# Silu on ScalarE with one product on VectorE for three of four row groups, and new engine orders, in a transformer block

### What is the reference?

```python
# x: (16, 512, 128) float32; 16 heads of width 64; inner width 352
def fp4_quant_dequant(x):                      # blocks of 16 along the last axis
    scale = jnp.maximum(jnp.max(jnp.abs(xb), axis=-1, keepdims=True) / 6.0, 1e-12)
    idx = jnp.searchsorted(_MID, jnp.abs(xb / scale))
    return (_GRID[idx] * jnp.sign(xb / scale) * scale).reshape(shape)

x = x + attention(layernorm(x))                # causal, with biases on q, k, v and the output
n = layernorm(x)
gate = fp4_linear(n, w_gate)                   # both operands through fp4_quant_dequant
y    = fp4_linear(n, w_up)
h    = jax.nn.silu(gate) * y
x = x + fp4_linear(h, w_down)
```

### What does the change do?

In row groups 1, 2 and 3, ScalarE evaluates `Silu` of the gate product straight into `th`, and VectorE multiplies that by the up product in one pass (`swiglu`). Group 0 keeps the old form: `Tanh` of half the gate, then (tanh + 1) * gate, then half of that times up. The gate's bank is now free after ScalarE's pass in the three groups. The first `silu` also waits until all exponentials are done. All orders are laid out anew: projections, scores, moves and inversions of attention stand elsewhere, the gate and up products of group 1 stand behind the last output projection, and the filler of the last part shrinks from 83 transposes to 38.

```diff
+    SILU_FROM = 1
...
-                nc.tensor.matmul(take_bank("gate", k, gate_taken, k + 1)[:, 0:NI], xqT[:, j, :], wgT[:, :], start=True,
+                nc.tensor.matmul(take_bank("gate", k, tanh_done if fu >= SILU_FROM else gate_taken, k + 1)[:, 0:NI], xqT[:, j, :], wgT[:, :], start=True,
                                  stop=True).then_inc(gate_done, 1)
...
+            def silu(fu, j):
+                k = 2 * fu + j
+                if k == 2 * SILU_FROM:
+                    for c in range(3):
+                        act.wait_ge(exp_done[c], 2 * PAIRS)
+                act.wait_ge(gate_done, k + 1)
+                if k > 1:
+                    act.wait_ge(h_done, k - 1)
+                nc.scalar.activation(th[:, j, :], bank_at["gate", k][:, 0:NI], ACT.Silu).then_inc(tanh_done, 1)
...
+            def swiglu(fu, j):
+                k = 2 * fu + j
+                if fu > 1:
+                    dve.wait_ge(hq_steps[fu - 2], UNIT)
+                dve.wait_ge(tanh_done, k + 1)
+                dve.wait_ge(up_done, k + 1)
+                nc.vector.tensor_tensor(hh[:, fu % 2, NI * j:NI * j + NI], th[:, j, :], bank_at["up", k][:, 0:NI],
+                                        ALU.mult).then_inc(h_done, 1)
...
 # TensorE, the end of its order
-            turn_on_pe(15, 2, 0); turn_on_pe(14, 0, 1); values(14); values(15); oproj(14); oproj(15); xq_turn(1)
-            turn_on_pe(14, 0, 0); turn_on_pe(15, 0, 0); turn_on_pe(15, 0, 1); gate_up(1, 0); values_late(14)
-            values_late(15); oproj_late(14); oproj_late(15); gate_up(1, 1); hq_turn(0); xq_turn(2); warm_end(5)
-            gate_up(2, 0); gate_up(2, 1); warm_end(30); xq_turn(3); warm_end(7); gate_up(3, 0); gate_up(3, 1); down(0)
-            hq_turn(1); warm_end(5); warm_end(26); down(1); hq_turn(2); down(2); hq_turn(3); down(3); warm_end(5)
-            warm_end(5)
+            oproj(14); oproj(15); turn_on_pe(14, 0, 1); turn_on_pe(15, 0, 1); turn_on_pe(15, 0, 0); values_late(14)
+            values_late(15); xq_turn(1); oproj_late(14); oproj_late(15); gate_up(1, 0); gate_up(1, 1); hq_turn(0)
+            xq_turn(2); warm_end(3); gate_up(2, 0); gate_up(2, 1); warm_end(16); xq_turn(3); warm_end(3)
+            gate_up(3, 0); gate_up(3, 1); down(0); hq_turn(1); down(1); warm_end(12); hq_turn(2); down(2)
+            warm_end(4); hq_turn(3); down(3)
...
 # VectorE, the end of its order
-            swiglu1(1, 0); swiglu2(1, 0); xq_grid(2); xq_up(2); residual_late(); xq_down(2); f_stats1(3)
-            swiglu1(1, 1); f_stats2(3); swiglu2(1, 1); f_var(3); hq_max(1); f_norm(3); hq_scale(1); xq_max(3)
-            xq_scale(3); hq_inv(1); xq_inv(3); swiglu1(2, 0); swiglu1(2, 1); xq_grid(3); swiglu2(2, 0); xq_up(3)
-            swiglu2(2, 1); xq_down(3); hq_max(2); hq_unit(1); hq_sign(2); hq_grid(1); hq_sign(1); hq_up(1)
-            hq_scale(2); hq_down(1); hq_inv(2); swiglu1(3, 0); swiglu1(3, 1); swiglu2(3, 0); swiglu2(3, 1); hq_max(3)
-            hq_grid(2); hq_scale(3); hq_up(2); hq_inv(3); hq_down(2); hq_unit(3); hq_set(2); hq_grid(3); hq_up(3)
-            hq_sign(3); hq_down(3); hq_set(3)
+            residual_late(); f_stats1(3); f_stats2(3); xq_grid(2); f_var(3); xq_up(2); xq_down(2); swiglu(1, 0)
+            f_norm(3); xq_max(3); swiglu(1, 1); xq_scale(3); xq_inv(3); hq_max(1); swiglu(2, 0); hq_scale(1)
+            xq_grid(3); hq_inv(1); xq_up(3); swiglu(2, 1); xq_down(3); hq_max(2); hq_unit(1); hq_sign(1); hq_scale(2)
+            hq_grid(1); hq_inv(2); hq_up(1); swiglu(3, 0); hq_down(1); hq_grid(2); swiglu(3, 1); hq_up(2); hq_max(3)
+            hq_sign(2); hq_scale(3); hq_down(2); hq_inv(3); hq_unit(3); hq_set(2); hq_grid(3); hq_sign(3); hq_up(3)
+            hq_down(3); hq_set(3)
```

More of the change, by code:

```diff
@@ L493, in _ @@
[L493 to L502, removed]
@@ L508, in _ @@
-            turn_on_pe(14, 0, 0); turn_on_pe(15, 0, 0); turn_on_pe(15, 0, 1); gate_up(1, 0); values_late(14)
-            values_late(15); oproj_late(14); oproj_late(15); gate_up(1, 1); hq_turn(0); xq_turn(2); warm_end(5)
-            gate_up(2, 0); gate_up(2, 1); warm_end(30); xq_turn(3); warm_end(7); gate_up(3, 0); gate_up(3, 1); down(0)
-            hq_turn(1); warm_end(5); warm_end(26); down(1); hq_turn(2); down(2); hq_turn(3); down(3); warm_end(5)
-            warm_end(5)
+            warm(20); x_turn(0); warm(7); biases(); project(0, 0); project(1, 0); project(0, 1); project(1, 1)
@@ new lines, in _ @@
+            scores(0, 1); scores(0, 0); scores(1, 0); scores(1, 1); scores(0, 2); scores(1, 2); project(2, 0)
+            project(2, 1); vproj(0); vproj(1); vproj(2); project(3, 0); vproj(3); vproj(4); project(3, 1)
+            scores(2, 2); vproj(5); vproj(6); x_turn(1); scores(2, 1); project(4, 1); scores(2, 0); scores(3, 2)
+            vproj(7); vproj(8); scores(3, 0); scores(3, 1); project(4, 0); project(5, 0); values(0); project(5, 1)
+            scores(4, 1); scores(4, 0); scores(4, 2); oproj(0); vproj(9); scores(5, 2); project(6, 1); values(1)
@@ new lines, in _ @@
+            scores(5, 0); project(6, 0); scores(5, 1); oproj(1); project(7, 1); vproj(10); scores(6, 1); vproj(11)
+            values(2); scores(6, 0); project(7, 0); project(8, 1); scores(6, 2); oproj(2); vproj(12); scores(7, 0)
+            scores(7, 2); values(3); project(8, 0); project(9, 0); scores(7, 1); values(4); project(9, 1)
+            scores(8, 1); oproj(3); scores(8, 0); project(10, 0); scores(8, 2); project(10, 1); oproj(4)
+            scores(9, 2); values(5); scores(9, 0); vproj(13); scores(9, 1); values(6); scores(10, 1); oproj(5)
@@ new lines, in _ @@
+            project(11, 0); scores(10, 0); scores(10, 2); project(11, 1); project(12, 1); oproj(6); scores(11, 0)
+            values(7); scores(11, 1); scores(11, 2); vproj(14); oproj(7); project(12, 0); vproj(15); project(13, 1)
+            scores(12, 0); values(8); scores(12, 1); scores(12, 2); project(13, 0); values(9); scores(13, 2)
+            scores(13, 1); project(14, 0); project(14, 1); oproj(8); scores(13, 0); values(10); project(15, 1)
+            scores(14, 1); project(15, 0); oproj(9); oproj(10); values(11); scores(14, 2); scores(15, 2)
@@ new lines, in _ @@
+            scores(15, 1); oproj(11); ffn_weights(); scores(14, 0); values(12); xq_turn(0); scores(15, 0); oproj(12)
+            gate_up(0, 0); gate_up(0, 1); values(13); turn_on_pe(15, 1, 0); turn_on_pe(15, 1, 1)
+            turn_on_pe(15, 2, 0); turn_on_pe(15, 2, 1); oproj(13); turn_on_pe(14, 0, 0); values(14); values(15)
+            oproj(14); oproj(15); turn_on_pe(14, 0, 1); turn_on_pe(15, 0, 1); turn_on_pe(15, 0, 0); values_late(14)
+            values_late(15); xq_turn(1); oproj_late(14); oproj_late(15); gate_up(1, 0); gate_up(1, 1); hq_turn(0)
@@ L550, in _ @@
             load_first(); moves(0); moves(1); moves(2); moves(3); moves(4); moves(5); moves(6); moves(7); moves(8)
-            moves(9); moves(10); moves(11); moves(12); moves(13); moves(14); store(0); store(1); store(2); store(3)
+            moves(9); moves(10); moves(11); moves(12); moves(13); moves(14); store(1); store(0); store(2); store(3)
             sp.wait_ge(stored[0], 16 * (DUOS // 2 + 1))
@@ L630, in wf9 @@
                 nc.gpsimd.tensor_tensor(blocks(wf_in[:, :]), blocks(wy), over_block(wsc, P, WBLK), ALU.mult).then_inc(wf_set, 1)
[L632 to L650, removed]
+            x_root(0); x_root(1); normalise(0, 1); normalise(0, 0); normalise(1, 0); move(0, 0); move(0, 4)
@@ new lines, in _ @@
+            move(0, 3); move(0, 5); move(0, 1); move(0, 2); normalise(1, 1); normalise(2, 1); wf4(); move(1, 0)
+            normalise(2, 0); move(1, 2); move(1, 4); move(1, 5); move(1, 1); move(1, 3); move(2, 4); move(2, 5)
+            move(2, 2); move(2, 0); move(2, 3); move(2, 1); normalise(3, 0); normalise(3, 1); normalise(4, 1)
+            res_bias(0); move(3, 5); move(3, 4); move(3, 2); normalise(4, 0); move(3, 3); move(3, 1); move(3, 0)
+            normalise(5, 0); move(4, 4); move(4, 0); move(4, 5); move(4, 2); move(4, 1); move(4, 3); normalise(5, 1)
@@ new lines, in _ @@
+            res_bias(1); normalise(6, 0); move(5, 3); normalise(6, 1); move(5, 2); move(5, 4); move(5, 1); move(6, 5)
+            move(6, 3); move(6, 4); move(6, 2); move(5, 0); move(5, 5); move(6, 0); move(6, 1); normalise(7, 0)
+            normalise(7, 1); normalise(8, 1); move(7, 0); move(7, 1); move(7, 4); move(7, 5); move(7, 3); move(7, 2)
+            normalise(8, 0); wf9(); move(8, 5); normalise(9, 0); move(8, 0); move(8, 2); normalise(9, 1); move(8, 3)
+            move(8, 4); move(8, 1); move(9, 0); move(9, 5); move(9, 1); normalise(10, 1); move(9, 2)
@@ new lines, in _ @@
+            normalise(10, 0); move(9, 4); move(9, 3); move(10, 4); move(10, 3); move(10, 0); normalise(11, 0)
+            normalise(11, 1); move(10, 2); move(10, 1); move(10, 5); f_root(0); normalise(12, 0); move(11, 1)
+            move(11, 2); normalise(12, 1); move(11, 5); move(11, 3); move(11, 0); move(11, 4); move(12, 3)
```

(118 more changed lines are left out.)

33 lines of the change are left out of this document (removed).

### Where does the old version spend its time?

One profiled execution on the slowest core, in us unless ns is written; L12 is line 12 of the kernel. 1 busy time (PEld: TensorE's weight loads), 2 busy tenths in 40 slices (PEclk: granted clock), 3 DMA queues, 4 the chain that ended last, 5 costly groups with the idle time before them and its releaser, 6 DMA issues.

```text
span 181.1 us, 4393 instructions; the slowest of 8 cores (178.8 to 181.1 us)
## 1 busy us (share of the span) xinstructions
PE 171.9 (95%) x1148; PEld 118.9 (66%) x1148; DVE 154.7 (85%) x496; ACT 140.8 (78%) x402; POOL 121.3 (67%) x219
## 2 busy tenths in 40 slices
PE   4759999999999999999999999999999999999985
PEld 4536566655656766557558565666566887798965
DVE  1475899999999989999999999999996469999940
ACT  2086999999989999999999999989978664413050
POOL 3202353959899999998997999979899853316000
PEclk9987999999999999999999999999999999999999
DMA  5776300756845757665747686666764100000012
GB/s 127 184 158 158 90 5 0 186 158 172 240 121 128 216 149 237 162 186 129 216 107 203 196 218 174 182 188 170 215 170 119 34 0 2 0 4 3 26 29 58
DMA packets 20999, 23.18 MB, mean 128 GB/s; under 512 B 10360, under 2 KB 15056, under 8 KB 20976
## 3 DMA queue, kind: packets, MB, share of 16 engines
q1 hardware_dynamic: 15216, 14.82, 30.0%
q0 software_dynamic: 2880, 7.18, 15.1%
q10 hardware_dynamic: 2880, 0.92, 2.1%
HBM read 3.24 MB, written 0.52 MB: 21 GB/s over the span
## 4 chain that ended last, share of the span: by engine, by line
PE 49%; issue 11%; DVE 10%; POOL 5%; ACT 3%; DVEq 1%; POOLq 0%; ACTq 0%
PE bank L359 9%; PE bank L325 9%; PE bank L475 5%; PE bank L301 5%; DVE sc L875 4%; PE bank L461 3%; POOL sc L586 3%; PE bank L428 3%; PE bank L430 3%; POOL pT L219 2%; PE bank L280 2%; DVE w_in L898 2%; PE bank L335 2%; PE bank L282 2%; PE bank L281 2%
## 5 line engine op out<-in xcount | busy, mean ns | idle before, releaser
L666 ACT ACTIVATE sc<-sc,negmax 128x384 f32<-128x384 f32 (+3 forms) x128 | 70.9, 571 | 0.9 <-DVE negmax L875 0.8
L586 POOL TENSOR_SCALAR sc<-sc,rinv 128x384 f32<-128x384 f32 (+1 forms) x96 | 51.2, 547 | 9.1 <-DVE rinv L885 8.3
L875 DVE CUSTOM_DVE_ANT_0 sc<-bank,mask 128x384 f32<-128x384 f32 (+3 forms) x128 | 55.6, 478 | 1.1 <-PE bank L325 1.1
L325 PE MATMUL bank<-k_sb,q_sb 64*128 64x128 f32 (+3 forms) x256 | 41.1, 450 | 0.2 <-DVE negmax L875 0.2
L359 PE MATMUL bank<-pT,v 128*64 128x384 f32 (+2 forms) x248 | 35.4, 406 | 0.2 <-issue 0.2
L325 PEld LDWEIGHTS bank<-k_sb,q_sb 64*128 64x128 f32 x256 | 21.4, 186 | 14.5 <-issue 9.3
L219 POOL DMA_DIRECT2D pT<-squares x48 | 24.7, 518 | 4.0 <-issue 2.0
L666 ACT ACTIVATION_READ_ACCUMULATOR sc<-sc,negmax 128x1 f32 x128 | 26.9, 210 | 0.0
L219 POOL DMA_DIRECT2D pT<-w_in x42 | 21.7, 519 | 5.0 <-DVE w_in L898 2.9
L359 PEld LDWEIGHTS bank<-pT,v 128*64 128x64 f32 x248 | 16.0, 136 | 13.5 <-issue 10.3
L898 DVE STREAM_TRANSPOSE squares<-sc 128x1024 f32<-128x1024 f32 (+1 forms) x23 | 23.4, 1043 | 1.2 <-POOL sc L586 0.4
(11 more groups left out here) (129 smaller groups left out, 293.5 us busy)
## 6 DMA issues: line engine op xcount, KB each, us to landing
pT<-squares SPq DMA_DIRECT2D x70, 80.0 KB, 2.6
pT<-w_in SPq DMA_DIRECT2D x70, 80.0 KB, 2.4
pT<-squares POOLq DMA_DIRECT2D x42, 80.0 KB, 2.7
...
```

What stands on the lines that cost most here:

```text
L325: last = nc.tensor.matmul(to[a][:, at:at + m], q_sb[rows, hs % 2, P * i:P * i + P], k_sb[rows, hs % 2, 0:m], start=True, stop=True)
L586: last = nc.gpsimd.tensor_scalar(p, p, rinv[:, h % 2, a, i:i + 1], 1.0, ALU.mult, ALU.mult)
L666: last = nc.scalar.activation(p, p, ACT.Exp, scale=-1.0, bias=negmax[:, he % 2, a, i:i + 1], accum_out=rsum[:, he % 2, a, i:i + 1])
L875: last = nc.vector.tensor_tensor_reduce(out=sc[:, h % 2, a, AT[i]:AT[i] + m], in0=bank_at[f"S{c}{a}", h][:, at:at + m], in1=mask[:, SEQ - ...
```

### How fast was the old version?

| | us |
|---|---|
| median of two runs | 184.17 |
| the profiled execution | 184.1 |
| its span, slowest core | 181.1 |
| TensorE matmul busy | 171.9 (95%) |
| VectorE busy | 154.7 (85%) |
| ScalarE busy | 140.8 (78%) |
| GpSimd busy | 121.3 (67%) |

### Faster or slower?

New time over old: 1.0247, so slower.

The changed kernel takes 189.57 us (median of 11 runs) against 184.63 us before (median of 10), a ratio of 1.0247 with a 95% interval of 1.0203 to 1.0291: 2.5% slower. The medians are of all runs, while the ratios leave out the slow ones, in which the cores of one die took longer at a lower granted clock. The profiled execution took 190.07 us; its slowest core spans 188.3 us, and its cores range from 184.6 to 188.3 us (before: 178.8 to 181.1).

A forecast was written before the change was run, and what follows sets the result against it. The prediction took VectorE to bound the last third. From 184.17 us it subtracted 2.3 us for the single product and 0.5 us for the new orders and earlier last residual: about 181.4 us, range 179.4 to 183.6.

The forecast's parts named there:

- reordering the middle would move it little: Middle, full on four engines with the same instructions: new orders and the earlier last residual together allowed a 0.5 us gain.
- The last residual, which was to come earlier: Last residual: its earlier place shared the 0.5 us gain allowed for the new orders.
- VectorE bounds the last part: Last third, as forecast: VectorE holds the kernel, busy 12.93 of 13.00 us from 154 to 167 us.
- the single product saves 2.6 us, of which 2.3 stay: Six halves on VectorE: one product replaces two passes, saving 0.42 to 0.45 us each; perhaps 0.3 us lost to idle time.
- the table load would be hidden: Before the first Silu: one possible ScalarE function table change, expected hidden in 3.37 us idle of 7.00 us.
- The way to the other side: First Silu held up, attention orders wait more: gives back 2.8 us, adds 1, for 185.2 us; no chance of its own.

### Why was the prediction wrong?

- **That reordering the middle would move it little, worth at most a gain of 0.5 us: this is the step that failed.** It was argued from four full engines and unchanged instructions. In the sum, all the new orders stood at 0.5 us of gain; on one core they measured about 7.5 us of loss, 4.65 in attention and 2.8 in the last part (below). With the old orders up to the second residual and the Silu part left in, the kernel took 183.05 us (0.9942 of the original); with the new ones it took 189.57. The main cause of the outcome is the new attention order. From first score to second residual it took 135.65 us instead of 131.00 on a core at full clock, and 3.72 of these 4.65 us are TensorE's own busy time for the same matmuls. The order changes between score, value and full size products 80 times instead of 61, and each change costs 0.20 us: three score blocks took 2.36 us together and 2.76 us apart, and a projection 0.69 us behind another one and 0.90 us between two score blocks. TensorE had been idle for 0.89 us of the 131.00, so it could not take this in. The other 0.93 us is idle time. The last residual, which was to come earlier, began 5.64 us after the second one for 5.61 in the original.
- **Cause and remedy are not the same.** When the original kernel's score blocks were pulled apart on TensorE alone, 61 to 80 changes, it took 192.89 us: 4.07 us more busy time and 3.9 us more idle time. Putting score blocks of the changed kernel side by side took 2.07 and 1.45 us off TensorE's busy time, but 192.02 and 189.97 us in all, because TensorE then waited for VectorE and ScalarE, whose orders had stayed. The cost per change is shown; that it could be got back alone is not, and the other engines' new orders under TensorE's old one were not run.
- **That VectorE bounds the last part: right.** It was busy 12.68 of 13.00 us there after the change as well. (This part is the last fifth of the time, not the last third, as the forecast has it.)
- **That the single product saves 2.6 us, of which 2.3 stay: right in kind, off in size, and eaten by the new order.** With the new orders and the old two passes, the part from second residual to VectorE's last step took 29.95 us; with the single product 28.03, a saving of 1.92 us. Pass against pass it is 3.5 us: from start to start, two passes of a half took 0.98 to 1.04 us, not 0.92, and the single product 0.43, not 0.5. But 1.2 us of that was lost again, because two long VectorE steps then fell more fully beside GpSimd's operations (1.59 and 1.64 us for 1.03). The original took 27.13 us for this part. So the new order of the last part cost 2.8 us under the old two passes, which the forecast had not priced. 1.07 us of it is the layer norm step, 1.67 for 0.60 us beside GpSimd; about 0.9 us is a grid step moved into this part from attention.
- **That the table load would be hidden: right for the changed kernel.** It took 1.28 us, and VectorE did not wait ahead of its first product. With the old attention orders it did wait there for the Silu pass, 0.33 us.
- **The way to the other side** was named (the new orders wait more, 185.2 us), but as waits; most of the loss is dearer work, not waiting, and it was given far too little weight and size.
- **What the profile before would have shown:** score blocks at 2.36 us for a whole pair and single blocks that add up to more, in a chain of waits that is TensorE from 53 to 90 us. Counting changes of kind in the two orders would have given 3.8 us of loss against 2.3 us of gain, so the direction, though not the whole 4.9 us.
